# Attention logits of two heads in one matmul of 128 rows, with the queries stacked by transfers

**Profile.** How to read it: one execution, slowest core, us unless ns; L and a number is a source line. 1 busy time by engine, 2 the same in 40 slices (tenths; PEclk the granted TensorE clock), 3 DMA queues, 4 the chain that set the end, 5 groups by cost and what they waited for, 6 DMA issues and landing times.

```text
span 1959.6 us, 51981 instructions
## 1 busy us (share of the span) xinstructions
PE 1708.8 (87%) x17309; PEld 1421.4 (73%) x17309; DVE 1329.7 (68%) x4615; ACT 971.2 (50%) x2803; POOL 1065.7 (54%) x1772
## 2 busy tenths in 40 slices
PE   3799999989899999999999999999999986546665
PEld 2587878778778888788878888788888865335554
DVE  5467777767677777777777777777777765335665
ACT  2355555555455555555555555555555543123332
POOL 2114555545455555555555555555555543468887
PEclk8899999999999999999999999999999997679999
DMA  4001100010000100000010000000000000148886
GB/s 126 8 14 21 21 17 17 19 19 19 19 19 19 18 21 17 16 19 19 19 19 19 19 19 19 19 19 19 19 19 19 18 13 13 45 110 198 205 202 155
DMA packets 97568, 80.15 MB, mean 41 GB/s; under 512 B 33835, under 2 KB 95224, under 8 KB 97528
## 3 DMA queue, kind: packets, MB, share of 16 engines
q1 hardware_dynamic: 68856, 60.46, 11.0%
q0 software_dynamic: 28672, 19.18, 5.4%
HBM read 51.63 MB, written 27.95 MB: 41 GB/s over the span
## 4 chain that ended last, share of the span: by engine, by line
PE 54%; issue 14%; DVE 14%; ACT 7%; POOL 4%; DMA 3%; another core or an unknown queue 2%; POOLq 0%; SPq 0%; DVEq 0%; ACTq 0%
PE bank L1055 15%; PE bank L964 7%; PE ps_m L964 5%; ACT p L787 4%; PE ps_yo L1067 4%; PE ps_lg L1111 3%; PE ps_lg L964 3%; PE ps_tr L986 3%; PE ps_yo L964 3%; PE ps_pt L1126 2%; DMA xg<-xrows,gid 2%; PE bank L1041 2%; PE ps_pt L964 2%; DVE rmax L1597 2%
## 5 line engine op out<-in xcount | busy, mean ns | idle before, releaser
L574 POOL DMA_INDIRECT table<-toki,slot x512 | 519.0, 1014 | 242.7 <-issue 196.9
L518 POOL TENSOR_TENSOR pool_pad<-pad_in 128x1 f32<-128x1 f32 x456 | 115.2, 253 | 399.9 <-PE ps_lg L1111 180.0
L787 ACT ACTIVATE p<-ps_lg,rmax 128x77 f32<-128x77 f32 x1024 | 235.6, 349 | 146.8 <-DVE rmax L1597 142.2
L1055 PE MATMUL bank<-h_h,wb 128*128 128x256 f16 x2048 | 267.6, 274 | 4.1 <-issue 2.1
L1055 PE MATMUL bank<-h_l,wb 128*128 128x256 f16 x2048 | 267.0, 274 | 0.0
L1055 PEld LDWEIGHTS bank<-h_l,wb 128*128 128x128 f16 x2048 | 201.2, 98 | 24.0
L1055 PEld LDWEIGHTS bank<-h_h,wb 128*128 128x128 f16 x2048 | 193.6, 98 | 28.7 <-issue 2.8
L590 POOL TENSOR_TENSOR rs<-nt,minushalf 128x2 f32<-128x2 f32 x128 | 92.5, 722 | 191.0 <-DVE nt L1501 178.7
L1532 DVE SCALAR_TENSOR_TENSOR h_l<-bank,h_h 128x512 f16<-128x512 f32 x256 | 174.9, 684 | 10.9 <-ACT h_h L768 6.1
L1597 DVE TENSOR_REDUCE rmax<-ps_lg 128x8 f32<-128x616 f32 x128 | 101.7, 795 | 87.2 <-PE ps_lg L1111 85.4
L773 ACT ACTIVATE h_h<-bank 128x512 f16<-128x512 f32 x128 | 76.9, 601 | 124.3 <-PE bank L1055 124.3
(11 more groups left out here) (287 smaller groups left out, 4613.0 us busy)
## 6 DMA issues: line engine op xcount, KB each, us to landing
ew<-in_egu_w SPq DMA_DIRECT2D x64, 256.0 KB
xrows<-xr SPq DMA_DIRECT2D x32, 320.0 KB
x<-in_x SPq DMA_DIRECT2D x32, 256.0 KB
out<-x SPq DMA_DIRECT2D x32, 256.0 KB
table<-toki,slot POOLq DMA_INDIRECT x512
ew<-in_edown_w SPq DMA_DIRECT2D x64, 128.0 KB
ctx<-in_ctxT SPq DMA_DIRECT2D x32, 77.0 KB, 2.0
stage_b<-in_k SPq DMA_DIRECT2D x1, 1024.0 KB, 8.2
```

What stands on the lines that cost most here:

```text
L518: return g.tensor_tensor(pool_pad[:, site:site + 1], pad_in[:, :], pad_in[:, :], ALU.mult)
L574: g.indirect_dma_start(out=table, out_offset=bass.IndirectOffsetOnAxis(ap=slot[:, t, k:k + 1], axis=0), in_=toki[:, t:t + 1], in_offset=No ...
L787: ins = a.activation(p32[:, h * S2:(h + 1) * S2], ps_lg[:, h // HB, h % HB * S2:(h % HB + 1) * S2], ACT.Exp, bias=rmax[r % 2][:, h:h + 1])
L1055: ins = mm(two(bank[j % 2])[:, m % 2, :], wb1[:, k, m * P:(m + 1) * P], hp[:, k, :], start=(i == 0 and k == 0), stop=(i == 1 and k == FK - 1))
```

**Starting point.**

| what | value |
|---|---|
| median of 3 runs | 1982.19 us (1975.52 to 1986.97) |
| the profiled execution's own time | 1961.39 us, span 1959.6 us |
| TensorE matmul busy | 1708.8 us (87%) |
| VectorE, ScalarE, GpSimd busy | 1329.7, 971.2, 1065.7 us |
| granted TensorE clock, whole span | 0.966 of full speed; 1.00 from 750 to 1500 us |
| matmul busy from 1000 to 1500 us | 482.98 of 500 us |
| transfers per batch from SyncE's queue in the loop | 4 (rows, output, context, x) |
| load of the context (77 KB), issue to landing | 2.0 us median |

**Reference program.**

```python
qp = einsum('bld,ed->ble', q, Wq)
idx = argmax(einsum('bld,bmd->blm', qp, kv), axis=-1)
mem = take_along_axis(kv, idx[..., None], axis=1)      # each token picks one context row
mk, mv = split(einsum('bld,ed->ble', mem, Wkv), 2)     # one key head of 16, shared by 16 heads
logits = einsum('bhld,bmd->bhlm', qh, mk) / sqrt(16)   # 16 heads of 16
attn = softmax(logits); out = einsum('bhlm,bmd->bhld', attn, mv) @ Wc.T
```

**Modification.** Before, a step of the logits is four terms (mask, high keys by high queries, low keys by high queries, high keys by low queries), each in two halves of 64 rows, added up in PSUM. Afterwards the terms lie in the 128 rows of one operand: 32 rows (two heads) of high queries, of low queries, of high queries again, and of a constant; against them the keys' high half twice, the low half, and the mask. One matmul then gives the logits of two heads. The queries are moved to their rows by 12 transfers a batch of 32 KB each, which SyncE issues. GpSimd writes the first 64 rows of the key block, VectorE the other 64.

```diff
-        kb_h, kb_l = sb("kb_h", [P, HB, S2], F16), sb("kb_l", [P, HB, S2], F16)
+        kb = sb("kb", [P, 2, S2], F16)
+        qs = sb("qs", [P, HB, C2, S], F16)
...
+            def stack_queries(b):
+                sp.wait_ge(qp_hi, b + 1)
+                w(sp, lg_rdy.sem, lg_rdy.nth(3, b - 1))
+                for at, half in ((0, qp_h), (2, qp_h), (1, qp_l)):
+                    if half is qp_l:
+                        sp.wait_ge(qp_lo, b + 1)
+                    for p in range(HB):
+                        sp.dma_start(qs[at * PR:(at + 1) * PR, p, :, :], half[p * PR:(p + 1) * PR, :, :]).then_inc(qs_in, 16)
...
+            def body(n):
+                if on(n - 1):
+                    stack_queries(n - 1)
+                if on(n - 2):
+                    store_x4(n - 2)
+                    store_rows(n - 2)
+                if on(n + 2):
+                    load_ctx(n + 2)
+                    load_x(n + 2)
...
             def take_keys(b):
...
-                g.tensor_tensor(kb_h[:, :, :], kr_h[:, :].unsqueeze(1).to_broadcast([P, HB, S2]), hm, ALU.mult).then_inc(kb_ok, 1)
-                g.tensor_tensor(kb_l[:, :, :], kr_l[:, :].unsqueeze(1).to_broadcast([P, HB, S2]), hm, ALU.mult).then_inc(kb_ok, 1)
+                g.tensor_tensor(kb[0:2 * PR, :, :], kr_h[0:2 * PR, :].unsqueeze(1).to_broadcast([2 * PR, 2, S2]),
+                                pairmask[0:2 * PR, :].unsqueeze(2).to_broadcast([2 * PR, 2, S2]), ALU.mult).then_inc(kb_ok, 1)
...
             def c_qp(b):
                 act.wait_ge(qp_rdy, b + 1)
+                w(act, qs_in, 16 * 3 * HB * b)
...
             def c_lg(r, b):
...
-                    pe.wait_ge(kb_ok, 2 * b + 2)
+                    pe.wait_ge(kb_ok, b + 1)
                     pe.wait_ge(mrow_ok, b + 1)
+                    pe.wait_ge(qs_in, 16 * 3 * HB * (b + 1))
...
-                for i, (keys, queries) in enumerate([(mrow, None), (kb_h, qp_h), (kb_l, qp_h), (kb_h, qp_l)]):
-                    for g_ in range(2):
-                        rows = slice(g_ * 64, (g_ + 1) * 64)
-                        ins = mm(ps_lg[:, g_, 0:HB * S2], row0[rows, :] if queries is None else queries[rows, c, tt], keys[rows, :, :],
-                                 start=(i == 0), stop=(i == 3))
+                for p in range(HB):
+                    ins = mm(ps_lg[:, p // 2, p % 2 * 2 * S2:(p % 2 + 1) * 2 * S2], qs[:, p, c, tt], kb[:, :, :], start=True, stop=True)
...
             def c_counts(b):
+                dve.wait_ge(handoff, b + 1)
+                w(dve, lg_rdy.sem, lg_rdy.nth(3, b - 1))
+                v.tensor_tensor(kb[2 * PR:3 * PR, :, :], kr_l[2 * PR:3 * PR, :].unsqueeze(1).to_broadcast([PR, 2, S2]),
+                                pairmask[2 * PR:3 * PR, :].unsqueeze(2).to_broadcast([PR, 2, S2]), ALU.mult)
                 dve.wait_ge(cnt_rdy, b + 1)
-                v.tensor_scalar(mrow[:, :, :], ps_tr[:, 2 * P:2 * P + S2].unsqueeze(1).to_broadcast([P, HB, S2]),
-                                0.0, NEG, ALU.is_equal, ALU.mult).then_inc(mrow_ok, 1)
+                v.tensor_scalar(kb[3 * PR:P, :, :], ps_tr[3 * PR:P, 2 * P:2 * P + S2].unsqueeze(1).to_broadcast([P - 3 * PR, 2, S2]),
+                                0.0, -BIG, ALU.is_equal, ALU.mult).then_inc(mrow_ok, 1)
```

More of the change, by code:

```diff
@@ L34 @@
 HS = 1.0 / 32
-NEG = -1e30
+BIG = 65504.0
+PR = 2 * DH
 XD = 4
@@ L130, in build @@
         before16 = sb("before16", [P, P], F16)
-        row0 = sb("row0", [P, P], BF16)
         iota_k = sb("iota_k", [P, S2])
@@ L135, in build @@
         headmask = sb("headmask", [P, HC])
-        halfmask = sb("halfmask", [P, HB])
+        pairmask = sb("pairmask", [P, 2])
         pad_in = sb("pad_in", [P, 1])
@@ L209, in build @@
         hot = sb("hot", [P, T2, S2], F16)
-        mrow = sb("mrow", [P, HB, S2], BF16)
         cnt = sb("cnt", [S2, 1])
@@ L292, in build @@
         handoff, kb_ok, ctx_hi = sem("handoff"), sem("kb_ok"), sem("ctx_hi")
-        qp_rdy, qp_hi, qp_lo = sem("qp_rdy"), sem("qp_hi"), sem("qp_lo")
+        qp_rdy, qp_hi, qp_lo, qs_in = sem("qp_rdy"), sem("qp_hi"), sem("qp_lo"), sem("qs_in")
         am_rdy, hot_ok, c_dve = sem("am_rdy"), sem("hot_ok"), sem("c_dve")
@@ L305, in build @@
         ac_hi, ac_lo = many("ac_hi", 4), many("ac_lo", 4)
-        dn_rdy, x4_ok, x4_out, tok_ok = sem("dn_rdy"), sem("x4_ok"), sem("x4_out"), sem("tok_ok")
+        dn_rdy, x4_ok, x4_out = sem("dn_rdy"), sem("x4_ok"), sem("x4_out")
         e_x, e_out = sems("e_x", XD), sems("e_out", 2)
@@ L418, in _ @@
             sp.dma_start(table.rearrange("(e c) o -> e (c o)", c=CAP), sent[:, :]).then_inc(table_dma, 16)
-            sp.wait_ge(consts2, 30)
+            sp.wait_ge(consts2, 28)
             for k in range(3):
@@ L426, in _ @@
             load_split(8)
[L427 to L436, removed]
-            with sp.Fori(3, NB - 2) as n:
[L438 to L444, removed]
+            def body(n):
[7 more added lines that the diff above has]
+                    load_x(n + 2)
+            for n in range(-1, 3):
+                body(n)
+            with sp.Fori(3, NB - 2) as n:
+                body(n)
+            for n in range(NB - 2, NB + 1):
+                body(n)
             store_rows(NB - 1)
@@ L470, in _ @@
             g.memset(before16[:, :], 1.0).then_inc(consts2, 1)
-            g.memset(row0[:, :], 0.0).then_inc(consts2, 1)
             g.memset(headmask[:, :], 1.0).then_inc(consts2, 1)
             g.memset(wide[:, :], 0.0).then_inc(consts2, 1)
-            pool.wait_ge(consts2, 5)
+            pool.wait_ge(consts2, 4)
             g.affine_select(out=ident[:, :], in_=ident[:, :], compare_op=ALU.not_equal, fill=1.0,
@@ L479, in _ @@
                             base=0, pattern=[[1, P]], channel_multiplier=-1).then_inc(consts2, 1)
-            g.affine_select(out=row0[:, :], in_=row0[:, :], compare_op=ALU.not_equal, fill=1.0,
-                            base=0, pattern=[[0, P]], channel_multiplier=1).then_inc(consts2, 1)
             g.affine_select(out=headmask[:, :], in_=headmask[:, :], compare_op=ALU.is_ge, fill=0.0,
@@ L486, in _ @@
                             base=P, pattern=[[-1, 3 * P]], channel_multiplier=1).then_inc(consts2, 1)
-            pool.wait_ge(consts2, 10)
+            pool.wait_ge(consts2, 8)
             g.affine_select(out=headmask[:, :], in_=headmask[:, :], compare_op=ALU.is_gt, fill=0.0,
                             base=DH, pattern=[[DH, HC]], channel_multiplier=-1).then_inc(consts2, 1)
[L490 to L493, removed]
+            pool.wait_ge(consts2, 9)
+            g.tensor_tensor(headmask[:, 0:HB], headmask[:, 0:HB], headmask[:, HB:HC], ALU.add).then_inc(consts2, 1)
+            pool.wait_ge(consts2, 10)
+            g.tensor_tensor(pairmask[:, :], headmask[:, 0:2], headmask[:, 2:HB], ALU.add).then_inc(consts2, 1)
             g.iota(iota_k[:, :], pattern=[[1, S2]], base=0, channel_multiplier=0,
@@ L513, in _ @@
             g.memset(pool_pad[:, :], 0.0).then_inc(consts2, 1)
-            pool.wait_ge(consts2, 30)
+            pool.wait_ge(consts2, 28)
             def plain(site):
@@ L549, in take_keys @@
                 g.tensor_tensor(kr_l[:, :], kr32[:, :], kr_h[:, :], ALU.subtract).then_inc(handoff, 1)
-                hm = halfmask[:, :].unsqueeze(2).to_broadcast([P, HB, S2])
                 pool.wait_ge(handoff, b + 1)
-                g.tensor_tensor(kb_h[:, :, :], kr_h[:, :].unsqueeze(1).to_broadcast([P, HB, S2]), hm, ALU.mult).then_inc(kb_ok, 1)
-                g.tensor_tensor(kb_l[:, :, :], kr_l[:, :].unsqueeze(1).to_broadcast([P, HB, S2]), hm, ALU.mult).then_inc(kb_ok, 1)
+                g.tensor_tensor(kb[0:2 * PR, :, :], kr_h[0:2 * PR, :].unsqueeze(1).to_broadcast([2 * PR, 2, S2]),
+                                pairmask[0:2 * PR, :].unsqueeze(2).to_broadcast([2 * PR, 2, S2]), ALU.mult).then_inc(kb_ok, 1)
             GROUPS = {"a": range(0, 2), "b": range(2, 3), "c": range(3, 4), "d": range(4, 6), "e": range(6, 7), "f": range(7, 8),
@@ L561, in scatter @@
                 if group == "a":
-                    pool.wait_ge(slots_ok, b + 1)
-                    pool.wait_ge(tok_ok, b + 1)
+                    pool.wait_ge(slots_ok, 2 * b + 2)
                 paced = {"b": (tr_rdy[4], b + 2), "f": (gu_rdy.sem, gu_rdy.nth(2, b + 1)), "g": (l0_rdy.sem, l0_rdy.nth(0, b + 3)),
@@ L718, in _ @@
             a.activation(tg[:, :], raw[:, 0:4], ACT.Tanh).then_inc(gates_tanh, 1)
-            act.wait_ge(consts2, 30)
+            act.wait_ge(consts2, 28)
             def ln_norm(i, b, src, dst):
@@ L1335, in last_batch @@
                 d_dn(1, b)
-            pe.wait_ge(consts2, 30)
+            pe.wait_ge(consts2, 28)
             pe.wait_ge(setup_lo, 5)
@@ L1580, in c_counts @@
                 v.tensor_copy(vc2[:, 0, DH:VW], cnt[:, :])
-                dve.wait_ge(handoff, b + 1)
                 cch.did(v.tensor_scalar(vc[:, :], vpc[:, :], cnt[:, 0:1], None, ALU.mult))
@@ L1673, in d_slots @@
                 rch.wait()
```

(5 more changed lines are left out.)

**Effect.** New time over old: 1.0503, so slower.

| what | before | after |
|---|---|---|
| median (10 runs each) | 1978.9 us | 2077.87 us (2063.31 to 2087.49) |
| ratio | | 1.0503, 95% interval 1.0473 to 1.0532 |
| the profiled execution's own time | 1961.39 us | 2084.49 us, span 2082.7 us |
| granted TensorE clock, whole span | 0.966 | 0.94 |
| issues per batch from SyncE's queue | 4 | 16 |

The forecast was 2012 us, at most 2045. The change costs 99 us, 3.1 us for each of 32 batches.

What follows compares the result with a forecast made beforehand. The prediction took TensorE to bound the loop: 2.0 us of added wait less 1.1 us saved on the logits gives 0.9 us a batch, 30 us over 32 batches, so 2012 us, between 1970 and 2045.

Steps and rivals of the forecast that it cites:

- TensorE sets the pace, and the logits stand in its fixed order: Steady loop: TensorE's matmuls fill 48 of every 50 us, so what the logits lose or gain reaches the end.
- The stack is complete about 2 us too late, 64 us in all: Ahead of the logits: twelve issues 0.50 us apart, landing 2.0 us later, idle TensorE about 2 us a batch.
- The other way that the forecast weighed: Query transfers: issues every 0.40 us, landing in 1.6 us, wait 0.3 us, about 1958 us; chance of faster 0.19.
- The four steps save 1.1 us a batch, 35 us: Logits: a step falls from 0.63 to about 0.36 us, saving 0.27 us, 1.1 us in four steps.
- The softmax steps move with the wait, at the price of the wait alone: Behind the logits: the softmax steps shift with TensorE's wait of about 2 us a batch; no further cost counted.
- GpSimd and VectorE do a little less for keys and mask, and neither ends a wait there: Key block and mask: both engines do slightly less work and neither ends a wait; no time counted.
- The transfers cost only the wait: Twelve query transfers a batch: only TensorE's idling of about 2 us is counted, nothing for the transfers themselves.

**Why the prediction missed: the direction was right, the size three times too small.**

**The main cause** is TensorE's wait for twelve transfers that one queue issues one after the other: it idles 3.15 us ahead of the first step of the logits in nearly every batch. With the transfers kept but not awaited the kernel took 1.011 of the time before, against 1.050 with the wait: 3.9% of 1979 us, 77 us or 2.4 us a batch, of the 99 us. (The changed kernel with half the bytes in each transfer, which ran beside that one, was 91 us slower than it.) The next largest part is the transfers themselves, 1.9 to 2.2% or about 40 us, and the stacked matmuls give back 0.8%, 16 us: 77 + 38 - 16 = 99 us. These three are steps from one kernel to the next, so they add up by construction, and their sizes depend on the order and are known to about a point. With the old matmuls kept, the transfers cost 2.2%, the wait for them another 6.6 points, and the stacked matmuls then give 3.7 points back. In both orders the wait is the largest part.

Two steps of the forecast carry the miss: its wait was too short, by the distance between issues, and it put the transfers themselves at nothing. Its gain of the matmuls came in full only behind the wait.

- *TensorE sets the pace, and the logits stand in its fixed order.* Right: the wait ahead of the logits and the shorter steps each changed the time.
- *The stack is complete about 2 us too late, 64 us in all.* Right in kind, mis-sized in its first term. The forecast took 0.50 us between issues, from loads of 256 and 128 KB in the tail. These transfers come 0.63 us apart within a group, eight in 4.98 us and four in 2.48 us; halving their bytes left eight at 4.99 us. The stack was complete 8.8 us after the first issue where 7.5 were forecast, and the wait was 3.15 us instead of 2. The other way that the forecast weighed, issues every 0.40 us, lay on the wrong side. Of the wait 2.5 us reach the distance of undisturbed batches (48.67 us with the transfers not awaited, 51.2 us with the wait and the clock at 1.00); part is taken from waits that came behind. Why an issue of 32 partitions takes longer than one of those loads was not tried. The trace of the kernel before had slower issues too, about 0.75 us apart at its start, so one distance from the tail was no safe price:

```profile
14.49 0.71 SPq L376 DMA_DIRECT2D stage<-in_wcT  x1
15.24 0.71 SPq L376 DMA_DIRECT2D stage<-in_gates_w  x1
16.00 0.73 SPq L418 DMA_DIRECT2D table<-sent  x1
```

- *The four steps save 1.1 us a batch, 35 us.* The matmuls were even shorter than forecast: a step went from 0.63 to 0.27 us, 1.4 us a batch. Behind the wait all of that arrived: the kernel with the old matmuls, the transfers and the wait took 2124.85 us, and beside it the one with stacked matmuls and half the bytes 2073.86, 1.6 us a batch less. But with no transfers at all the kernel gained only 0.8%, 16 us, and an undisturbed batch 0.6 us (49.03 to 48.45). TensorE then comes to the values' spread and to the routing positions before they are ready, and waits 0.37 and 0.26 us there. The forecast took the saving as if all that followed were ready.
- *The softmax steps move with the wait, at the price of the wait alone.* Incomplete. Behind 3.15 us of idling the granted clock fell in many batches from 1.00 to 0.50, eight matmuls took 1.67 us instead of 0.87, and such batches were 52.1 to 53.6 us long instead of 51.2. With the wait filled by idle matmuls the clock was 0.969 over the span instead of 0.94 and the time 0.5 to 1.6% lower, 10 to 33 us that are part of the wait's share above. The Trainium skill, page "TensorE: Matmul & The Clock Gate", section "Part 1: The HAM clock gate", says that the throttled clock is the default and activity releases it; the trace agrees (0.50 from 926 to 928 us, 1.00 again from 930).
- *GpSimd and VectorE do a little less for keys and mask, and neither ends a wait there.* Right for GpSimd (0.44 us a batch for the key block instead of 1.40), wrong for VectorE: its part of the key block and the mask take 0.69 us instead of 0.47, and without the transfers it is VectorE's values, ready 0.2 us later than before, that end the 0.37 us wait named above.
- *The transfers cost only the wait.* This is the step that failed outright: the sum had no term for the transfers themselves. The kernel before with the same transfers into a tile that nobody reads took 1.022 of its time (1.014 to 1.029). The trace puts most of the loss into single long batches and the work behind the loop, not into the undisturbed batch (49.15 us instead of 49.03). In some long batches ScalarE, VectorE or GpSimd stand for 2 to 9 us until something that the profile doesn't name, and ScalarE's such waits rose from 16 to 37 us; but with the wait filled by idle matmuls, and the same transfers, they were 16 us. So the cost of the transfers is shown and its path is not: whether it is their bytes or their number stays open.

Of the issue the Trainium skill, page "DMA: Bandwidth & Descriptors", section "Issuing engines are not separate DMA queues", says that the sequencer's time to start a DMA is usually small beside the DMA itself. Here one issue takes 0.63 us, a third of the 1.89 us from the start of the last issue to its landing, and twelve in a row take 7.5 us, four times that.

**What to carry to other kernels.**

Before moving operands by transfers inside a loop, count the issues on one queue, take their distance from the trace (the longest one seen, if none of the same shape is there), and compare last issue plus landing with the time at which the bottleneck engine asks for the data. Halving the bytes of each transfer did not shorten this wait; fewer issues might, by an estimate of 0.63 us for each one less, which no run tried. Price the transfers themselves too: 384 of them cost 2% with nobody waiting. An idle gap of TensorE can cost more than its length: behind 3.15 us of it, batches with a fall of the clock were 3.4 to 4.9 us longer than without the wait. And a saving on TensorE pays only as far as the inputs of the next work are early: of 1.4 us a batch, 0.6 us arrived without the wait, all of it behind the wait.

**What the runs showed that was not expected.**

- 12.6 MB more of transfers, which raised the DMA queue's share of 16 engines only from 11.0% to 13.5%, cost 2% of the time though no engine shows a wait for them in the loop.
- The clock does not fall in every batch behind the same wait: behind 3.14 us at 1028.93 eight matmuls took 0.87 us, behind 3.18 us at 1348.09 they took 1.66 us.
- An engine can stand with its input ready. In the changed kernel with the transfers kept and not awaited, TensorE started the transposes at 646.92 us (0.63 us long), and ScalarE, which the code lets wait for nothing else there, took them at 653.54:

```profile
653.54 0.60 ACT L736 ACTIVATE xt_h<-ps_tr 128x512 f16<-128x512 f32 x1 [6.76 <-remote]
```
